# Four changes of order in a two-layer attention and feed-forward kernel: the rank count, the context turns, the last output product, the last feed-forward block

**Trace summary.** One profiled execution on the slowest core, in us unless ns is written; L12 is line 12 of the kernel. 1 busy time (PEld: TensorE's weight loads), 2 busy tenths in 40 slices (PEclk: granted clock), 3 DMA queues, 4 the chain that ended last, 5 costly groups with the idle time before them and its releaser, 6 DMA issues. The chain is left out here.

```text
span 1506.9 us, 19754 instructions
## 1 busy us (share of the span) xinstructions
PE 1268.1 (84%) x6068; PEld 695.8 (46%) x6082; DVE 1092.9 (73%) x2494; ACT 867.2 (58%) x1876; POOL 346.1 (23%) x234
## 2 busy tenths in 40 slices
PE   4888988888888887598999848999999999999943
PEld 2444444444444444466999822345225522542331
DVE  5999999998999999541222257745886588667887
ACT  3989999998999999232121106532563256325521
POOL 2212200220021000021000056800770176027400
PEclk8989989998999999779999979999999999999976
DMA  7668843783377232475555350110011001100100
GB/s 223 200 204 232 210 133 133 188 223 113 127 196 222 104 122 84 135 251 180 200 172 179 136 185 1 29 29 14 1 29 29 28 0 28 28 14 1 29 0 28
DMA packets 105728, 167.37 MB, mean 111 GB/s; under 512 B 8872, under 2 KB 63224, under 8 KB 104368
## 3 DMA queue, kind: packets, MB, share of 16 engines
q1 hardware_dynamic: 100352, 158.67, 34.6%
q0 software_dynamic: 1984, 4.72, 1.0%
q10 hardware_dynamic: 3312, 3.02, 0.6%
HBM read 130.74 MB, written 10.47 MB: 94 GB/s over the span
## 5 line engine op out<-in xcount | busy, mean ns | idle before, releaser
L456 ACT ACTIVATE a_prob<-a_prob,a_neg_max 128x512 f32<-128x512 f32 x512 | 369.2, 731 | 18.9 <-DVE a_neg_max L578 18.3
L578 DVE CUSTOM_DVE_ANT_0 a_prob<-a_bank,a_mask 128x512 f32<-128x512 f32 x512 | 331.9, 675 | 1.3 <-PE a_bank L350 1.3
L350 PE MATMUL a_bank<-a_k_packed,a_q_packed 96*128 96x512 bf16 x512 | 188.5, 403 | 85.7 <-DVE a_neg_max L578 70.6
L596 DVE SCALAR_TENSOR_TENSOR a_attn<-a_prob,a_coef 128x512 f32<-128x512 f32 x256 | 198.2, 775 | 14.2 <-PE a_bank L350 10.4
L1733 ACT ACTIVATE c_prob<-c_prob 128x1024 f32<-128x1024 f32 x128 | 134.9, 1056 | 120.5 <-DVE c_prob L1859 119.9
L1859 DVE TENSOR_SCALAR c_prob<-c_scores 128x1024 f32<-128x1024 f32 x128 | 153.4, 1211 | 53.5 <-PE c_scores L1436 52.0
L359 PE MATMUL a_bank<-ident,a_attn 128*128 128x128 f32 x1024 | 166.3, 287 | 7.9 <-ACT a_attnT L464 7.5
L359 PEld LDWEIGHTS a_bank<-ident,a_attn 128*128 128x128 f32 x1024 | 125.2, 146 | 98.2 <-issue 55.9
L1383 POOL TENSOR_TENSOR c_key_sum<-c_key_sum,c_prob 128x1024 f32<-128x1024 f32 x64 | 151.9, 2374 | 8.8 <-POOL c_key_sum L1383 4.1
L464 ACT COPY a_attnT<-a_bank 128x512 f32<-128x512 f32 x256 | 149.4, 585 | 6.8 <-PE a_bank L359 6.6
L1436 PE MATMUL c_scores<-c_qT,kT 64*128 64x512 f32 x512 | 135.6, 639 | 18.8 <-DVE c_prob L1859 13.5
(11 more groups left out here) (287 smaller groups left out, 1824.0 us busy)
## 6 DMA issues: line engine op xcount, KB each, us to landing
a_mask<-in_mask_Bx16xSxS_ff_dram SPq DMA_DIRECT2D x64, 1024.0 KB, 5.5
b_w<-in_L_ffn_W_dram SPq DMA_DIRECT2D x24, 1024.0 KB, 4.8
a_k_packed<-a_part SPq DMA_DIRECT2D x96, 128.0 KB, 5.4
a_q_packed<-a_part SPq DMA_DIRECT2D x96, 128.0 KB, 5.4
b_w_all<-in_L_ffn_W_dram SPq DMA_DIRECT2D x8, 1024.0 KB, 12.1
c_recip_b<-c_recip_d SPq DMA_DIRECT2D x14, 512.0 KB, 5.6
x_sorted<-zeros SPq DMA_DIRECT2D x24, 128.0 KB, 5.6
b_x_slots<-x_sorted SPq DMA_DIRECT2D x24, 128.0 KB, 2.8
```

The lines of the kernel that those rows point to most:

```text
L350: pe.matmul(score_ps[n % 4][:, :], q_packed[:, hm, q * P:(q + 1) * P], k_packed[:, hm, :], start=True, stop=True).then_inc(S["scores"], 1)
L456: act.activation(tile, tile, ACT.Exp, bias=neg_max[:, h % 2, q, m:m + 1], scale=-1.0, accum_out=row_sum[:, h % 2, m, q:q + 1]).then_inc(S[ ...
L578: dve.tensor_tensor_reduce(prob[:, h % 2, q, m, :], score_ps[(u * MAPS + m) % 4][:, :], mask[:, h % 2, q, :], -1.0, 3.0e38, ALU.add, ALU.m ...
L596: dve.scalar_tensor_tensor(out=attn[:, h % 2, q, :], in0=prob[:, h % 2, q, 1, :], scalar=coef[:, h % 2, q:q + 1], in1=prob[:, h % 2, q, 0, ...
```

**Old kernel.**

| what | us |
|---|---|
| median of 3 runs | 1513.86 |
| the profiled execution, time | 1508.65 |
| the profiled execution, span | 1506.9 |
| TensorE matmul busy | 1268.1 (84%) |
| VectorE busy | 1092.9 (73%) |
| ScalarE busy | 867.2 (58%) |
| first batch's keys and values, L920 and L924, last two stretches of 28 and 32 matmuls | 12.62 + 13.90 |
| last batch: first reciprocal of the second half, to the end of the last output store's issue | 1419.28 to 1504.70 |

**Computes.**

```python
x = x + L0_xattn(layernorm(x), ctx, ctx, mask, ...)   # differential attention, 16 heads, 2 maps
x = x + L0_ffn(layernorm(x), ...)                     # 8 experts, top 1 of a softmax router
x = x + L1_xattn(layernorm(x), ctx, ...)              # 16 heads of 64, scores clipped to +-11
x = x + L1_ffn(layernorm(x), ...)                     # the block below
...
def act_quant(x):                                     # per token
    scale = 127.0 / clip(max(abs(x), -1), 1e-05)
    return clip(round(x * scale), -128, 127) / scale
...
h = bit_linear(x, w1)                                 # 256 -> 1024, ternary weights
h = depthwise_conv1d(h.transpose(0, 2, 1), conv_w, conv_b)   # 3 taps along the sequence
h = silu(h.transpose(0, 2, 1))
return bit_linear(h, w2)                              # 1024 -> 256
```

**Change tried.**

1. `count_tokens` is issued after two of the key and value jobs (the two context turns), where it was issued after three (a key product more).
2. In the third stage the two context turns of the next batch are issued ahead of the last `key_sums` of this batch, where they came behind it.
3. In the last batch's output product the four `spread_last` stand between the `last_out` of the first half, the first `top_half` stands between the second and the third `normalise_last`, `turn_top` comes after the third tile of the second half instead of the second, and `add_last(0)` comes ahead of `token_scales`.
4. In the last FFN both down products of the batch before come after all eight wide products; VectorE adds the first of them at tile 6 and the second after tile 7.

```diff
-        COUNT_AFTER, ROOT_AFTER, N_BEFORE_ROOT = 3, 5, 10
+        COUNT_AFTER, ROOT_AFTER, N_BEFORE_ROOT = 2, 5, 10
...
-        DOWN_AFTER = (4, 5)
...
+                        if p == PAIRS and not last:
+                            for j in EARLY[:DK]:
+                                job(b + 1, False, j)
                         if p and p != HALF_PAIRS + 1:
                             key_sums(b, first, p - 1)
                     if not last:
                         for j in EARLY:
-                            job(b + 1, False, j)
+                            if j >= DK:
+                                job(b + 1, False, j)
...
-                        for q in range(TOK_TILES):
+                        for q, after in enumerate(((), (0, 1), (2,), (3,))):
                             last_out(q, range(HALF_PAIRS))
-                        for g in range(HALF_PAIRS, PAIRS):
-                            spread_last(g)
+                            for g in after:
+                                spread_last(HALF_PAIRS + g)
                         pe.wait_ge(S["normed"], BATCH * PAIRS)
                         for q in range(TOK_TILES):
                             last_out(q, range(HALF_PAIRS, PAIRS))
-                            if q == 1:
+                            if q == 2:
                                 turn_top(b)
...
                 for f in range(HID_TILES):
                     wide(BATCH, f)
-                    if f in DOWN_AFTER:
-                        down(BATCH - 1, DOWN_AFTER.index(f))
+                for half in range(2):
+                    down(BATCH - 1, half)
...
                     if last:
-                        top_half(b, 0)
                         for g in range(HALF_PAIRS, PAIRS):
                             normalise_last(g)
+                            if g == HALF_PAIRS + 1:
+                                top_half(b, 0)
                         top_half(b, 1)
                         top_both(b)
-                        token_scales(b)
                         dve.wait_ge(S["bo_added"], BATCH)
                         add_last(0)
+                        token_scales(b)
                         add_last(1)
...
-                    if f in (5, 6):
-                        add_ffn(BATCH - 1, f - 5)
                     if f == 6:
+                        add_ffn(BATCH - 1, 0)
                         top_half(BATCH, 0)
                 first_tap(BATCH, HID_TILES - 1)
                 last_tap(BATCH, HID_TILES - 1)
+                add_ffn(BATCH - 1, 1)
                 top_tail()
```

**Effect.** The kernel now needs 0.68% less time.

| | kernel before | kernel after |
|---|---|---|
| median, us (6 runs each) | 1512.59 (1512.04 to 1516.53) | 1503.57 (1500.22 to 1504.51) |
| ratio, 95% interval | | 0.9932 (0.9918 to 0.9945) |
| the profiled execution, time | 1508.65 | 1503.66 |
| its span | 1506.9 | 1501.9 |

The change makes the kernel faster: 9.0 us by the medians, and 8.3 to 12.4 us by the interval (0.0055 and 0.0082 of 1512.59). The ratio is formed from all runs and not from the two medians, here and in the experiments. The two spans differ by 5.0 us only, so one pair of executions is not read by its ends. The traces are compared stretch by stretch instead.

What follows compares the result with a forecast made beforehand. The four changes were taken to act under different bounds, VectorE setting the pace in the last FFN. Net gains of 5.4, 2.7, 0 and 0.4 us sum to 8.5 us, from 1513.9 to about 1505.4 us, range 1501.5 to 1510.5 us.

Steps and rivals of the forecast that it cites:

- the last feed-forward block: Last FFN, VectorE setting the pace: waits of 2.37 and 3.52 us go, first down product about 0.5 us late; net 5.4 us.
- the token count: Before the experts: counting first brings slots, scatter and first sorted rows forward by 2.8 us; net 2.7 us.
- The step that was mis-sized: Experts' start: TensorE starts when sorted rows land, at 690.23 after 4.43 us of idling; part of the count's net 2.7 us.
- The forecast for the context turns: End of a batch: ScalarE copies the turned context straight behind its SiLUs, so earlier turns change nothing; net 0.
- The forecast for the output product: Last batch's output product: TensorE's 0.61 us wait for the maxima goes, but scales come later on VectorE; net 0.4 us.
- the spreads in themselves bring nothing: Output product: spreads and maxima only change places, since the last spread still follows the same TensorE work.
- The forecast's way to a slower kernel: Key and value products: longer TensorE idling halves the clock, their 26.5 us double and hold back experts; near 1530 us.

**Why the prediction was right.**

The kernel took 1503.6 us where 1505.4 us had been forecast: faster by 9.0 us in the medians (95%: 8.3 to 12.4 us), against a forecast of 8.5 us. A second measurement gave a ratio of 0.9941 (0.9921 to 0.9961), 5.9 to 11.9 us. That the total came within 0.5 us is partly luck. The parts as the traces show them add up to 10.1 us at the least (5.8, 2.7, 0.9 and 0.7 us, below), 1.6 us more than forecast, and both intervals hold 10.1 us as well as 8.5 us. So the totals bear out the sum, but the sizes of the small parts rest on the traces. Of the 1.8 us between the forecast time and the median, 1.3 us come from the kernel before, whose median was 1513.9 us when the forecast was made and 1512.6 us over six runs.

The main cause is the last feed-forward block. VectorE sets the pace there, and with the down products between the wide ones it had stood 2.37 and 3.52 us for a wide product. With all wide products ahead, both waits are gone and 0.15 us remains as a wait for the first down product. The stretch from the last batch's statistics to the last maxima went from 44.53 to 38.75 us, 5.8 us; with this part alone it went to 38.53 us, and the kernel was 2.0 to 6.6 us faster. The forecast was 5.4 us: it reckoned with the 3.6 us that the first down product had taken, and it took 3.24 us.

The second part is the token count, moved ahead of a key product. The forecast was 2.7 us, from the 3.41 us between the one-hot mask, which marks each token's expert, and the reading of the counts, and that interval fell to 0.68 us in the trace. The scatter and the load of the sorted rows followed at the same distance, and the key and value products ended 0.8 us later against the mask, as forecast, without delaying the experts.

The step that was mis-sized is what TensorE's shorter idling does. The forecast took the 4.43 us of waiting for the sorted rows only as a sign that the slots set the start. They also sent the first expert products to the lower clock: the granted clock was 0.50 from 692 to 696 us, and 64 products took 9.79 us. In the kernel after it was 1.00 and they took 7.41 us. Four products whose result nobody reads, added in that wait with the count left where it was, gave 7.41 us too, so one execution shows that the idling decides and not the count. It gives 2.6 us at the best, but with the count alone moved the clock fell all the same, to 0.50, after waits of 1.48 and 1.51 us, and 0.9 us was left. The upper clock stayed in one of the four profiled executions with the count moved; that one had waits of 0.89 and 1.52 us, and its key products had run about 0.5 us longer. What decides between them was not tested. The Trainium skill's page "TensorE: Matmul & The Clock Gate", section "What's actually happening", says that the clock follows how busy the array has been of late, and that the same kernel shows different numbers of slow products from run to run; the traces agree, for the same 64 products took 7.41 us in one profiled execution of the changed kernel and 9.04 us in another.

The forecast for the context turns was 0, and the trace bears it out. The context was turned at 1129.0 us and ScalarE, busy with SiLUs, copied it from 1131.36 us on. The Trainium skill's page "TensorE: Matmul & The Clock Gate", section "Architectural detail: the array is 16× 32×32, not 1× 128×128", calls ScalarE's queue strictly first in, first out; the trace agrees, for the finished turns waited 2.4 us behind the SiLUs. With the turns put back behind the last sums, the kernel measured 0.9942 of the one before, against 0.9941 with the whole change.

The forecast for the output product was 0.4 us, and 0.67 us was measured, the same within 0.01 us in all four executions that have the new order. The 0.61 us for which TensorE had waited for the maxima went. The moves within this part were not measured one by one, so that the spreads in themselves bring nothing is argued and not shown.

The forecast's way to a slower kernel, a clock at half speed over the first batch's key and value products, did not come: TensorE idled 2.87 us ahead of the counts, but those products took 16.13 and 13.90 us, where they had taken 3.75, 12.62 and 13.90 us.

The count's own total stays open: with the count alone moved the ratio was 0.9988 (0.9968 to 1.0007), which holds the 3.6 us that its trace shows, and 0 too.

**What to carry to other kernels.**

- Where one engine sets the pace and waits for work of another that stands behind something less urgent, the wait in the timeline is the gain, less what the moved work makes wait in turn: 5.89 us of waits gave 5.8 us. In the old order the second wait also grew from 3.52 to 4.54 us in an execution in which the down product ran at the lower clock and took 3.59 us instead of 2.58 us; in the new order that product runs under the maxima. An engine that copies results late, as ScalarE did here behind its SiLUs, makes an earlier producer worthless.
- Idle time of TensorE ahead of a block of products has two prices, the wait and the slower products behind it. The second is not sure to go with the first: shortening 4.43 us of idling gave 0.8 to 0.9 us of it in three executions and 2.6 us in one.
- In a kernel of 1500 us, parts of some microseconds are read from stretches between two fixed events of the trace and not from the spans. Some stretches repeat to some hundredths where nothing was changed (20.98 us for the output product in all four executions with its old order); others do not (720.2 to 722.3 us from the experts' first ReLU to the last batch's reciprocals in those four, 44.5 to 45.6 us for the last FFN in its old order). So a stretch needs a second execution of the same code before a small difference in it is believed.

**What the runs showed of the hardware.**

- The same first stage took 656.2 to 662.0 us up to the one-hot mask in eight profiled executions, with no change in its code; why stays open. The experts' loop, in contrast, took 169.86 or 169.87 us from its first ReLU to the gather in all eight.
- A wait of 2.1 to 2.5 us in batch 0 was followed by products at the lower clock in three executions (one of the changed kernel, the one with products added and the one with the turns put back; 78.9 to 79.2 us from batch 0's first scores to the copy ahead of its small turns) and by little or no loss in the other five (76.95 to 77.16 us), which include another execution of the changed kernel. What sets this was not tested.
